# Regrouping the TensorE blocks between the score banks of an attention stage, and the order of products inside a bank

## The chip, the cores and the metric

The kernel runs on one core of a Trainium2 chip. The metric is the device time of one execution in microseconds; smaller is better. All times below are of that core.

## What is computed

A block in macaron form over x of shape (8, 512, 128), in float32: half a mixture-of-experts layer, attention, and half the same mixture-of-experts layer again, each on the layer-normalised x and added to it.

```python
x = x + 0.5 * ffn(layernorm(x))     # 8 experts of 128x128, top 2 by gate score, relu
x = x + attn(layernorm(x))          # 16 heads of 8 channels, rotary, causal
x = x + 0.5 * ffn(layernorm(x))

q = cos * q + rotate_half(q) * sin  # k the same
scores = einsum('bhqd,bhkd->bhqk', q, k) / sqrt(8)
scores = where(causal, scores, -inf)
out = einsum('bhqk,bhkd->bhqd', softmax(scores), v)   # then out @ Wo.T
```

## The kernel before

There are five streams of instructions, one for each engine, written out by hand with semaphores; nothing is scheduled by a planner. What an engine does comes in the order in which its block of code says it, and an engine that waits holds up all that stands behind.

The attention stage (between the two mixture-of-experts stages) works through 8 sequences (`half`, `par`), each in four **slots** t = 0 to 3 of four heads (`slot` in each engine's block), each slot in ten **iterations** k. Queries and keys are stored as sums of three bfloat16 parts. Steps t = 0 and 1 of a sequence stand in rows 0 to 63 of the stacks `qst` and `kst` and t = 2 and 3 in rows 64 to 127 (`row_tile`), so that products of two steps can use two halves of TensorE's array at once.

Scores are computed twice. The **score bank** (S, `s_products`, L449) holds queries by keys, and VectorE takes the row maxima from it (`maxima`, L985, mask and maximum in one instruction, with a read of the result behind it). The **transposed bank** (ST, `st_products`, L457) holds keys by queries with the maxima already subtracted through extra rows of the stacks; ScalarE takes its exponential to `prob` (`exponential`, L732). The score banks run 22 iterations ahead (`LEAD`), so TensorE's iteration k of a slot issues ST bank k of this slot and the score bank of iteration (k + 2) of a later step (`both_banks`). Both kinds of a bank are 512 columns, in one or two products. ST banks alternate between two PSUM banks, and a bank waits for the exponential of two banks before. Score banks go round three PSUM banks by `S_USES`; the one of iteration 9 uses that of iteration 7, the one of iteration 7 that of iteration 5, the others one that VectorE emptied earlier.

```python
S_USES = (0, 1, 2, 0, 1, 2, 0, 1, 2, 1)
pe.wait_ge(s_taken, n + 1 + S_FREE - S_SINCE[k])     # in s_waits
```

Between the banks TensorE does the rest of the attention:

- `max_transpose` (L501), at k = 3: the maxima of the next step, split in three parts by GpSimd (`split_maxima`, L1146 to L1153), are transposed; ScalarE copies them at k = 4 (`take_max`, L740) and SyncE stores them into the stack.
- `weighted` (L514): the weighted sums of the slot before, in four blocks j = 0 to 3 (512, 384, 256 and 128 queries wide, eight matmuls each), at k = 3, 5, 7, 9. The first waits for GpSimd's causal selects (L1136) of that slot; behind the last, after iteration 9's exponential, ScalarE empties the bank (`take_weighted`, L744).
- `to_tokens` (L524): transposes the sums of two slots before, at k = 1 (3 for t = 2). VectorE then divides by the row sums (`normalised`, L994 and L996) behind its own iteration 1.
- Once a sequence, in the slot t = 1 that follows it: `to_channels` (L325) at k = 5, ScalarE's copy (`take_channels`, L748) at k = 7, `output` (L534, the product with Wo) at k = 8; VectorE adds it to x (`add_output`, L1005) at t = 2 ahead of its iteration 0. The four operations share one PSUM bank with `to_tokens`.

In an iteration TensorE issues the ST product, the score product, then the second of each where there are two.

Of the kernel before, what the change touches and what calls it, by code (L numbers as in the profile page):

```python
# [57 lines left out]
def build(nc, x_in, w_q, w_qs, w_k, w_ks, w_v, w_o, w_gate, b_gate, w1_in, b1_in, w2_in, b2_in,  # L58
          cos_in, sin_in, mask_in, ident_in, pad_in, b2_rows_in, out):
    ctx = ExitStack()  # L60
    with ctx:
# [91 lines left out]
        s_psum, s_taken = sem("s_psum"), sem("s_taken")  # L153
# [20 lines left out]
        S_USES = (0, 1, 2, 0, 1, 2, 0, 1, 2, 1)  # L174
        S_SINCE = [next(d for d in range(1, BANKS) if S_USES[(k - d) % BANKS] == S_USES[k]) for k in range(BANKS)]
        S_FREE = max(S_SINCE)
        MAX_AT = 3

        NORM_AT, XT_AT, V_AT, ROTATE_AT, FIRST_MAX_AT = 2, 5, 7, (9, 12), 14
        MAX_STEP = LEAD // BANKS - 1  # L180
# [10 lines left out]
        def moved(half, par, t, steps):  # L191

            dw, t = divmod(t + steps, STEPS)
            dh, par = divmod(par + dw, 2)
            return half + dh, par, t
# [6 lines left out]
        def exists(half, par, t, k=0):  # L202

            return not isinstance(half, int) or 0 <= 2 * half + par < B
# [115 lines left out]
        def _(pe):  # L320
# [164 lines left out]
            def both_banks(here, ahead, k):  # L485

                here_products, ahead_products = st_products(*here, k), s_products(*ahead)
                st_waits(*here, k)
                st_last = next(here_products)
                s_waits(*ahead)  # L490
                s_last = next(ahead_products)
                st_more, s_more = next(here_products, None), next(ahead_products, None)
                (st_more or st_last).then_inc(st_psum, 1)
                (s_more or s_last).then_inc(s_psum, 1)

            def max_transpose(half, par, t):
                step = STEPS * (2 * half + par) + t
# [21 lines left out]
            def to_tokens(half, par, t):  # L519
                w = 2 * half + par  # L520
                pe.wait_ge(pv_taken, STEPS * w + t + 2)
                pe.wait_ge(out_taken, 6 * w + t + 1)
                for c in range(C):
                    last = nc.tensor.transpose(t1[:, c * P:(c + 1) * P], o_t[:, c * P:(c + 1) * P], ident[:])  # L524
                last.then_inc(out_psum, 1)

            def to_channels(half, par):
                pe.wait_ge(out_taken, 6 * (2 * half + par) + 5)
                transposes(t1, o_tok).then_inc(out_psum, 1)
# [8 lines left out]
            def slot(half, par, t, beside=None):  # L538


                here, newest = (half, par, t), moved(half, par, t, MAX_STEP)
                behind, out_of = moved(half, par, t, -1), moved(half, par, t, -2)
                for k in range(BANKS):
                    ahead = scores_ahead(half, par, t, k)
                    if exists(*here) and exists(*ahead):
                        both_banks(here, ahead, k)
                    elif exists(*here):
                        st_bank(*here, k)
                    elif exists(*ahead):
                        s_bank(*ahead)  # L550
                    if k == (3 if t == 2 else 1) and exists(*out_of):
                        to_tokens(*out_of)
                    if k == MAX_AT and exists(*newest):
                        max_transpose(*newest)
                    if k in (3, 5, 7, 9) and exists(*behind):
                        weighted(*behind, k // 2 - 1)
                    if t == 1 and exists(*out_of):
                        if k == 5:
                            to_channels(*out_of[:2])
                        elif k == 8:  # L560
                            output(*out_of[:2])
                    if k == 5 and beside:
                        beside()

# [5 lines left out]
            for n in range(LEAD):  # L570
                t, k = divmod(n, BANKS)
# [41 lines left out]
        def _(act):  # L613
# [136 lines left out]
            def slot(half, par, t, beside=None):  # L750
                here, newest = (half, par, t), moved(half, par, t, MAX_STEP)
                behind, out_of = moved(half, par, t, -1), moved(half, par, t, -2)
                for k in range(BANKS):
                    if exists(*here):
                        exponential(*here, k)
                    if k == MAX_AT + 1 and exists(*newest):
                        take_max(*newest)
                    if k == 7 and t == 1 and exists(*out_of):
                        take_channels(*out_of[:2])
                    if k == 7 and beside:  # L760
                        beside()
                if exists(*behind):
                    take_weighted(*behind)
# [35 lines left out]
        def _(dve):  # L799
# [208 lines left out]
            def slot(half, par, t, beside=None):  # L1008
                out_of = moved(half, par, t, -2)
                done = moved(half, par, t, -3)  # L1010
                for k in range(BANKS):
                    if k == 0 and t == 2 and exists(*done):
                        add_output(*done[:2])
                    ahead = scores_ahead(half, par, t, k)
                    if exists(*ahead):
                        maxima(*ahead)
                    if k == 1 and exists(*out_of):
                        normalised(*out_of)
                if beside:
                    beside()  # L1020
# [236 lines left out]
```

## Time and profile before

| | |
|---|---|
| median of 3 runs (range) | 601.82 us (600.3 to 602.18) |
| the profiled execution: its time, its span | 606.54 us, 604.8 us |
| TensorE matmul busy, of the span | 549.5 us, 91% |
| VectorE | 504.4 us, 83% |
| ScalarE | 366.6 us, 61% |
| GpSimd | 242.9 us, 40% |
| attention stage, steady part | some 195 to 440 us |
| VectorE's maxima (L985), 512 instructions | 234.8 us, 523 ns each |
| ScalarE's exponentials (L732), 320 | 182.3 us, 600 ns each |
| TensorE's weight loads for the score products (L449), 512 | 34.4 us, 96 ns each |
| TensorE's weighted sums (L514), 1024 matmuls | 96.8 us, 453 ns each |

The profile is one execution as the hardware profiler recorded it. PE is TensorE's matmuls, DVE VectorE, ACT ScalarE, POOL GpSimd, SPq SyncE's DMA issue. A matmul's end is modelled, and matmuls overlap, so a busy TensorE isn't one at its peak; what counts is when the next one starts. In the timeline, alike instructions in a row are merged into one line with their count.

### The profile page before, as it was taken

The page shows a single profiled execution, that of the slowest core. Times are in us where ns is not written, and L with a number is a line of the kernel's source. Part 1 is how long each engine was busy: PE and PEld are TensorE (multiplying, and loading weights), DVE is VectorE, ACT ScalarE, POOL GpSimd, SP SyncE. Part 2 cuts the span into 40 slices and gives each one's busy share as a digit, 9 for nine tenths or more (in the row PEclk, how much of TensorE's full clock was granted, in tenths as well). Part 3 has the DMA queues.
Part 4 walks back from the last instruction along what each step waited for, and adds up shares of the span by engine and source line. Part 5 has one row for each costly group of instructions (what it writes and reads, how often), then busy time and mean ns, then how long its engine had stood idle before and what let it go on. Part 6 is the DMA issues. An engine that isn't in the chain of part 4 may idle for free.

```text
span 604.8 us, 15182 instructions
## 1 busy us (share of the span) xinstructions
PE 549.5 (91%) x4144; PEld 329.0 (54%) x4144; DVE 504.4 (83%) x2219; ACT 366.6 (61%) x708; POOL 242.9 (40%) x495
## 2 busy tenths in 40 slices
PE   1999999999977989999989989999988999999997
PEld 1877887888842223333333333333322388888886
DVE  4799888988888899898989999898971278888886
ACT  3555656655421677776776767676756555555552
POOL 2126654665446445444444544355432311111110
PEclk9999999999966699999999999999978899999999
DMA  8601011151340112111111112110000000000001
GB/s 238 127 2 44 11 52 52 52 105 52 94 115 15 53 43 56 56 47 37 55 54 44 44 47 54 43 41 25 2 4 2 1 1 19 18 17 17 17 19 35
DMA packets 24958, 27.42 MB, mean 45 GB/s; under 512 B 6224, under 2 KB 20560, under 8 KB 24784
## 3 DMA queue, kind: packets, MB, share of 16 engines
q1 hardware_dynamic: 22544, 25.78, 16.4%
q10 hardware_dynamic: 2368, 1.12, 0.7%
q8 instruction: 17, 0.28, 0.2%
q14 instruction: 29, 0.24, 0.1%
HBM read 18.10 MB, written 8.39 MB: 44 GB/s over the span
## 4 chain that ended last, share of the span: by engine, by line
PE 52%; DVE 29%; issue 10%; ACT 6%; POOL 1%; DMA 1%; DVEq 1%; SPq 0%; ACTq 0%; POOLq 0%
PE bank L360 14%; DVE bank L985 13%; PE bank L514 6%; PE bank L346 5%; PE bank L457 5%; PE bank L348 5%; PE bank L347 5%; DVE row_max L985 4%; PE bank L449 3%; ACT prob L732 3%; PE bank L325 3%; DVE acc L904 2%; PE bank L524 2%; DVE x L904 1%; PE bank L534 1%
## 5 line engine op out<-in xcount | busy, mean ns | idle before, releaser
L985 DVE CUSTOM_DVE_ANT_0 bank<-bank,mask 128x512 f32<-128x512 f32 (+3 forms) x512 | 234.8, 523 | 20.4 <-PE bank L449 19.5
L732 ACT ACTIVATE prob<-bank 128x512 f32<-128x512 f32 x320 | 182.3, 600 | 84.7 <-PE bank L457 77.2
L1136 POOL TENSOR_SCALAR_AFFINE_SELECT prob<-prob 128x256 f32<-128x256 f32 x256 | 100.1, 409 | 142.0 <-ACT prob L732 141.9
L449 PE MATMUL bank<-kst,qst 61*128 61x512 bf16 (+3 forms) x512 | 125.5, 319 | 15.5 <-DVE row_max L985 10.3
L457 PE MATMUL bank<-qst,kst 64*128 64x512 bf16 (+3 forms) x512 | 124.9, 313 | 8.9 <-ACT prob L732 7.9
L904 DVE SCALAR_TENSOR_TENSOR acc<-bank,weight,acc 128x128 f32<-128x128 f32 x384 | 111.4, 344 | 23.1 <-PE bank L360 20.8
L656 ACT ACTIVATE hidden<-bank,b 128x512 f32<-128x512 f32 x96 | 65.9, 691 | 63.1 <-PE bank L348 62.2
L360 PEld LDWEIGHTS bank<-w,hidden 128*128 128x128 f32 x768 | 98.0, 191 | 10.5 <-issue 2.2
L360 PE MATMUL bank<-w,hidden 128*128 128x128 f32 x768 | 102.7, 277 | 0.4 <-DVE acc L904 0.4
L457 PEld LDWEIGHTS bank<-qst,kst 64*128 64x128 bf16 x512 | 40.9, 95 | 108.5 <-ACT prob L732 74.7
L514 PE MATMUL bank<-prob,v_win 128*9 128x512 f32 (+3 forms) x1024 | 96.8, 453 | 1.1
L985 DVE DVE_READ_ACCUMULATOR2_ANT row_max<- 128x1 f32 x512 | 72.3, 141 | 0.0
L346 PE MATMUL bank<-xt_f_hi,w_lo 128*128 128x512 f32 x128 | 59.8, 467 | 3.5 <-DVE b L949 1.8
L449 PEld LDWEIGHTS bank<-kst,qst 61*128 61x128 bf16 x512 | 34.4, 96 | 37.0 <-DVE row_max L985 31.4
L347 PE MATMUL bank<-xt_f_hi,w_hi 128*128 128x512 f32 x128 | 51.0, 399 | 0.0
L348 PE MATMUL bank<-xt_f_lo,w_hi 128*128 128x512 f32 x128 | 51.0, 398 | 0.0
L1062 POOL TENSOR_TENSOR ln_f_rstd<-ln_f_var,minus_half 128x4 f32<-128x4 f32 x16 | 16.6, 1041 | 65.6 <-DVE ln_f_var L815 65.6
L1069 POOL TENSOR_TENSOR xt_f_lo<-xt_f,xt_f_hi 128x512 fp32r<-128x512 f32 x16 | 20.5, 1284 | 48.0 <-ACT xt_f_hi L627 48.0
L360 PEld LDWEIGHTS bank<-w,prob 128*128 128x128 f32 x256 | 32.5, 191 | 7.8 <-DVE acc L904 6.1
L360 PE MATMUL bank<-w,prob 128*128 128x128 f32 x256 | 34.9, 279 | 1.3 <-DVE acc L904 1.0
L514 PEld LDWEIGHTS bank<-prob,v_win 128*9 128x9 f32 x1024 | 15.9, 88 | 30.4 <-issue 27.5
L1083 POOL TENSOR_TENSOR prob<-prob 128x512 f32<-128x512 f32 x16 | 20.5, 1280 | 29.1 <-DVE prob L879 29.1
(101 smaller groups left out, 706.8 us busy)
## 6 DMA issues: line engine op xcount, KB each, us to landing
qk_parts_dram<-qk_parts SPq DMA_DIRECT2D x48, 128.0 KB, 2.3
qst<-qk_parts_dram SPq DMA_DIRECT2D x64, 64.0 KB
kst<-qk_parts_dram SPq DMA_DIRECT2D x32, 96.0 KB
kst<-qk_parts_dram SPq DMA_DIRECT2D x32, 64.0 KB
qst<-qk_parts_dram SPq DMA_DIRECT2D x64, 32.0 KB
out<-x SPq DMA_DIRECT2D x8, 256.0 KB, 2.3
kst<-qk_parts_dram SPq DMA_DIRECT2D x32, 32.0 KB
x<-in_x SPq DMA_DIRECT2D x2, 256.0 KB, 4.5
```

The source lines that it names most:

```text
L346: nc.tensor.matmul(dst, w("lo"), xt("hi"), start=True, stop=False)
L347: nc.tensor.matmul(dst, w("hi"), xt("hi"), start=False, stop=False)
L348: return nc.tensor.matmul(dst, w("hi"), xt("lo"), start=False, stop=True)
L360: last = nc.tensor.matmul(pb[e % 2][:, c * P:(c + 1) * P], hidden[e % len(hidden)][:, c * P:(c + 1) * P], w2[:, e, :], start=True, stop=True)
L449: yield nc.tensor.matmul(sm[S_USES[k]][:, col:col + width], qst[par][rows, h, i * P:(i + 1) * P], kst[par][rows, h, 0:width], start=True, ...
L457: yield nc.tensor.matmul(st[k % 2][:, col:col + width], kst[par][rows, h, j * P:(j + 1) * P], qst[par][rows, h, j * P:T], start=True, stop ...
L514: last = nc.tensor.matmul(pv[32 * hh:32 * hh + VW, j * P:T], v_win[:, par, j, HG * t + hh, :], prob[t % 2][:, at:at + width], start=(j == ...
L656: nc.scalar.activation(hidden[e % len(hidden)], pa[e % 2][:, :], ACT.Relu, bias=b1[:, e:e + 1]).then_inc(ffn[f]["h"], 1)
L732: nc.scalar.activation(prob[t % 2][:, k * T:(k + 1) * T], st[k % 2][:, :], ACT.Exp, scale=SCALE).then_inc(st_taken, 1)
L904: last = nc.vector.scalar_tensor_tensor(out=acc[:, c, :] if e < E - 1 else here, in0=pb[e % 2][:, c * P:(c + 1) * P], scalar=weight[:, par ...
L985: last = nc.vector.tensor_tensor_reduce(out=scores, in0=scores, in1=mask[:, T - width:T], scale=1.0, scalar=NEG, op0=ALU.add, op1=ALU.max, ...
L1136: nc.gpsimd.affine_select(out=out, in_=out, compare_op=ALU.is_ge, fill=0.0, base=0, pattern=pattern, channel_multiplier=-1).then_inc(causa ...
```

## The change

It moves work between iterations, on TensorE, VectorE and ScalarE, and adds or removes no instruction:

- the weighted sums come in three blocks: j = 0 at k = 3 as before, j = 1 at k = 5 (6 for t = 2), j = 2 and 3 together at k = 8;
- `to_tokens` stands directly in front of j = 1, and VectorE's `normalised` behind its iteration 5 (6);
- `to_channels` stands behind j = 3 at k = 8 of t = 1, ScalarE's copy behind iteration 9 instead of 7;
- `output` moves to t = 2, k = 2, ahead of the transpose of the maxima, and `add_output` from VectorE's iteration 0 to 3;
- in a bank with two products of each kind the order is ST, S, S, ST instead of ST, S, ST, S, and the score bank is reported first.

```diff
-        MAX_AT = 3
+        MAX_AT, OUT_AT, LAST_SUMS_AT = 3, (5, 5, 6, 5), 8
@@ both_banks
-                st_more, s_more = next(here_products, None), next(ahead_products, None)
+                s_more = next(ahead_products, None)
+                st_more = next(here_products, None)
+                (s_more or s_last).then_inc(s_psum, 1)
                 (st_more or st_last).then_inc(st_psum, 1)
-                (s_more or s_last).then_inc(s_psum, 1)
@@ slot of TensorE
-                behind, out_of = moved(half, par, t, -1), moved(half, par, t, -2)
+                behind, out_of, done = (moved(half, par, t, -n) for n in (1, 2, 3))
-                    if k == (3 if t == 2 else 1) and exists(*out_of):
-                        to_tokens(*out_of)
+                    if t == 2 and k == 2 and exists(*done):
+                        output(*done[:2])
                     if k == MAX_AT and exists(*newest):
                         max_transpose(*newest)
-                    if k in (3, 5, 7, 9) and exists(*behind):
-                        weighted(*behind, k // 2 - 1)
-                    if t == 1 and exists(*out_of):
-                        if k == 5:
-                            to_channels(*out_of[:2])
-                        elif k == 8:
-                            output(*out_of[:2])
+                    if k == OUT_AT[t] and exists(*out_of):
+                        to_tokens(*out_of)
+                    if exists(*behind):
+                        for j in {MAX_AT: (0,), OUT_AT[t]: (1,), LAST_SUMS_AT: (2, 3)}.get(k, ()):
+                            weighted(*behind, j)
+                    if t == 1 and k == LAST_SUMS_AT and exists(*out_of):
+                        to_channels(*out_of[:2])
@@ slot of ScalarE
-                    if k == 7 and t == 1 and exists(*out_of):
+                    if k == 9 and t == 1 and exists(*out_of):
                         take_channels(*out_of[:2])
@@ slot of VectorE
-                    if k == 0 and t == 2 and exists(*done):
+                    if k == 3 and t == 2 and exists(*done):
                         add_output(*done[:2])
-                    if k == 1 and exists(*out_of):
+                    if k == OUT_AT[t] and exists(*out_of):
                         normalised(*out_of)
```

How the order moves, at the two places that the prediction speaks of. First TensorE, slot t = 3 of the first sequence, from the second half of iteration 7 to the end of iteration 9 (bank2, bank3 and bank7 are the score banks, bank0 and bank1 the transposed ones, bank4 the weighted sums). Before:

```order
L449 MATMUL bank3<-kst1,qst1 128x256
L514 MATMUL bank4<-prob0,v_win 9x256 x4
L457 MATMUL bank0<-qst0,kst0 128x384
L449 MATMUL bank2<-kst1,qst1 128x512
L457 MATMUL bank0<-qst0,kst0 128x128
L457 MATMUL bank1<-qst0,kst0 128x256
L449 MATMUL bank3<-kst1,qst1 128x128
L457 MATMUL bank1<-qst0,kst0 128x256
L449 MATMUL bank3<-kst1,qst1 128x384
L514 MATMUL bank4<-prob0,v_win 9x128 x4
```

And with the change (the line numbers are one higher from there on):

```order
L457 MATMUL bank1<-qst0,kst0 128x128
L457 MATMUL bank0<-qst0,kst0 128x384
L449 MATMUL bank2<-kst1,qst1 128x512
L457 MATMUL bank0<-qst0,kst0 128x128
L515 MATMUL bank4<-prob0,v_win 9x256 x4
L515 MATMUL bank4<-prob0,v_win 9x128 x4
L457 MATMUL bank1<-qst0,kst0 128x256
L449 MATMUL bank3<-kst1,qst1 128x128
L449 MATMUL bank3<-kst1,qst1 128x384
L457 MATMUL bank1<-qst0,kst0 128x256
```

The last two sums stand together in front of iteration 9, and its two score products side by side between the two transposed ones. Second VectorE, around the normalisation of slot t = 3; before, between the maxima of iterations 1 and 2:

```order
L985 ISA bank2,row_max<-bank2,mask 128x384
L985 ISA row_max 128x1
L994 RECIPROCAL o_rcp<-bank6 128x16
L996 TENSOR_TENSOR o_tok<-bank6,o_rcp 128x4x32
L985 ISA bank3,row_max<-bank3,mask 128x256
```

And with the change, between those of iterations 5 and 6:

```order
L986 ISA bank3,row_max<-bank3,mask 128x512
L986 ISA row_max 128x1
L995 RECIPROCAL o_rcp<-bank6 128x16
L997 TENSOR_TENSOR o_tok<-bank6,o_rcp 128x4x32
L986 ISA bank7,row_max<-bank7,mask 128x128
```

The two instructions have moved past the maxima of four banks.

## Rows read from the trace of the kernel before

**Rows 1.** Stretches view, one sequence: length, busy time of PE, PEld, DVE, ACT, POOL, clock, DMA.
```profile
300.31:334.82 34.51, 31.73 (x289) 11.66 (x289) 31.92 (x138) 24.77 (x50) 16.24 (x50) 1.00 0.17 48
```

**Rows 2.** Waits view, 235 to 440 us: total us, times, longest.
```profile
DVE bank L985 <- PE bank L449: 11.4, 27, 1.0
```

**Rows 3.** Timeline of VectorE, slot t=3: start, length, instruction, idle time before it.
```profile
328.48 0.30 DVE L985 CUSTOM_DVE_ANT_0 bank<-bank,mask 128x128 f32<-128x128 f32 x1
...
331.39 0.14 DVE L985 DVE_READ_ACCUMULATOR2_ANT row_max<- 128x1 f32 x1
...
334.50 0.25 DVE L994 RECIPROCAL o_rcp<-bank 128x16 f32<-128x16 f32 x1
...
334.99 0.42 DVE L985 CUSTOM_DVE_ANT_0 bank<-bank,mask 128x256 f32<-128x256 f32 x1
...
336.65 0.30 DVE L985 CUSTOM_DVE_ANT_0 bank<-bank,mask 128x128 f32<-128x128 f32 x1 [0.15 <-PE bank L449]
```

**Rows 4.** Timeline of TensorE, from iteration 9 of slot t=3 to L501 of t=0.
```profile
331.59 0.23 PE L449 MATMUL bank<-kst,qst 61*128 61x128 bf16 x1
331.65 0.27 PE L457 MATMUL bank<-qst,kst 64*128 64x256 bf16 x1
331.77 0.32 PE L449 MATMUL bank<-kst,qst 61*128 61x384 bf16 x1
332.02 0.41 PE L514 MATMUL bank<-prob,v_win 128*9 128x128 f32 x8
...
332.80 0.39 PE L449 MATMUL bank<-kst,qst 61*128 61x128 bf16 x2
...
334.82 0.22 PE L501 MATMUL bank<-ident_bf,max_parts 128*48 128x128 bf16 x1 [0.17 <-issue]
```

**Rows 5.** Timeline of ScalarE in the same stretch.
```profile
331.58 0.60 ACT L732 ACTIVATE prob<-bank 128x512 f32<-128x512 f32 x1 [0.59 <-PE bank L457]
332.07 0.59 ACT L732 ACTIVATE prob<-bank 128x512 f32<-128x512 f32 x1
332.55 0.59 ACT L744 COPY xt_a<-bank 128x512 f32<-128x512 f32 x1
```

**Rows 6.** Timeline of GpSimd in the same stretch.
```profile
332.34 1.13 POOL L1136 TENSOR_SCALAR_AFFINE_SELECT prob<-prob 128x256 f32<-128x256 f32 x3 [1.57 <-ACT prob L732]
333.41 0.20 POOL L1146 CAST max_parts<-row_max 128x16 bf16<-128x16 f32 x1
```

**Rows 7.** Timeline of VectorE and TensorE in slot t=1, and VectorE's two anchors behind it.
```profile
309.95 0.38 PE L449 MATMUL bank<-kst,qst 61*128 61x512 bf16 x1
310.25 0.83 PE L514 MATMUL bank<-prob,v_win 128*9 128x384 f32 x8
310.33 0.30 DVE L985 CUSTOM_DVE_ANT_0 bank<-bank,mask 128x128 f32<-128x128 f32 x1
311.02 0.66 PE L325 MATMUL bank<-ident,o_tok 128*128 128x128 f32 x4
311.60 0.39 PE L457 MATMUL bank<-qst,kst 64*128 64x512 bf16 x1
...
313.64 1.16 PE L534 MATMUL bank<-w_o,ln_a_xn 128*128 128x128 f32 x8 [0.26 <-ACT ln_a_xn L748]
314.73 0.28 PE L457 MATMUL bank<-qst,kst 64*128 64x256 bf16 x1
315.54 0.30 DVE L985 CUSTOM_DVE_ANT_0 bank<-bank,mask 128x128 f32<-128x128 f32 x1 [1.03 <-PE bank L449]
...
320.56 0.33 DVE L985 CUSTOM_DVE_ANT_0 bank<-bank,mask 128x128 f32<-128x128 f32 x1
...
344.73 0.30 DVE L985 CUSTOM_DVE_ANT_0 bank<-bank,mask 128x128 f32<-128x128 f32 x1 [0.22 <-PE bank L449]
```

**Rows 8.** The end of the stage: TensorE's timeline, then the stretches view of its slot t=1.
```profile
448.21 0.27 PE L501 MATMUL bank<-ident_bf,max_parts 128*48 128x128 bf16 x1 [1.18 <-POOL max_parts L1153]
448.20:461.30 13.10, 11.13 (x72) 4.05 (x72) 4.88 (x20) 7.83 (x17) 4.04 (x13) 0.76 0.02 4
```

## Prediction

> **What bounds the kernel now.** The change touches only the attention stage, so I read the stretches view for one sequence of that stage first [rows 1]: in 34.5 us VectorE is busy for 31.92 and TensorE for 31.73, at full clock, ScalarE for 24.77. Two engines are nearly full, so the question is which of them waits for the other, and where. The waits view names the bank that VectorE lacks [rows 2]. Over 205 us VectorE waited 11.4 us, in 27 pieces, for a bank of scores. So I followed one slot (four heads, ten iterations k) along the timelines of the four engines. The anchor is D, the moment VectorE takes up the maxima of iteration 4; it comes at 328.48 in the slot t=3 and at 336.65 in the next one, and VectorE had stood idle 0.15 us before the second [rows 3]. Between the two D's a closed chain runs, and every link of it ends when the next begins:
> - D to X, 3.11 us. VectorE works through iterations 4 to 7 without a pause and reads out the last maximum at 331.39 plus 0.14 [rows 3]; TensorE's scores of iteration 9 (L449) start at X = 331.59, 0.06 later [rows 4]. They have to wait for that read-out, because iterations 7 and 9 share one of the three score banks.
> - X to the exponential of iteration 9, 0.48 us: the transposed bank's second half starts at 331.65 and runs 0.27 [rows 4], the exponential at 332.07 [rows 5].
> - From there to the transpose of the maxima (L501), 2.75 us. GpSimd's three selects run from 332.34, 0.36 apart, its split of the maxima from 333.41, and L501 starts at 334.82, 1.41 after the split began [rows 4, 6]. ScalarE meanwhile empties the weighted sums (332.55) and computes two more exponentials [rows 5].
> - L501 to the next D, 1.83 us: the first weighted block, the bank of iteration 4, and VectorE takes it up [rows 3, 4].
>
> The sum is 8.17 us, the slot's length. The four D's of a sequence, 310.33, 320.56, 328.48, 336.65 and then 344.73, are 10.23 (t=1), 7.92 (t=2), 8.17 (t=3) and 8.08 (t=0) apart [rows 3, 7]: 34.40 us.
>
> **The change part by part.** *Fewer blocks on TensorE.* Between banks TensorE switches to 32-bit blocks. A bank's 512 columns take 0.21 us at 2.4 GHz and a block starts 0.30 after the bank in front of it (309.95 to 310.25), so going in costs about 0.1; the blocks of 384 and of 128 columns are busy for 0.83 and 0.41 us [rows 4, 7], 0.21 per 128 columns, and the first holds up what follows for 0.77, 310.25 to 311.02, so 0.14 of it is not columns. Before, a sequence has 20 blocks, after it 13. The transposes that followed a weighted block did so after the same 0.77 [rows 7], so joining may save only the entry: 7 x 0.1 to 7 x 0.24, or 0.7 to 1.7 us per sequence. It is on the path only where TensorE is what VectorE waits for. From D to X it isn't: after the change TensorE has 0.58 of transposes (311.02 to 311.60 for four of the same form) and 0.77 of sums [rows 7] behind iteration 5, then three banks, then the joined last two sums (0.43 + 0.21 + 0.13), and so reaches iteration 9 about 3.4 to 3.6 us after D. VectorE gives the bank back at 3.6, as follows. I take nothing for the blocks.
>
> *VectorE's normalisation moves from behind iteration 1 to behind iteration 5 (6 for t=2).* It takes 0.49 us, from 334.50 to 334.99 [rows 3]. Where it was, it lay in front of the 0.15 that VectorE stood idle anyway; the chain did not pass through it. Where it goes, it lies between D and X. D to X grows from 3.11 to 3.60, and the idle time in front of the next D grows instead. The transposes that it waits for move with it; they start where a block starts now, 0.08 before D (310.25 against 310.33 in t=1) [rows 7], and end 0.5 after it, while iterations 4 to 7 fill 3 us of VectorE, so iteration 5's maxima end later and this adds no wait. Nor do the others that move: the output's addition goes to iteration 3, in front of D, where VectorE will be idle; no DMA is issued elsewhere in the order, and SyncE's loads wait for counts that grow as before. Bounds: 0 if TensorE came to X later anyway, 0.49 if not; I take 0.49.
>
> *The inner pair of products.* In four of ten banks the order becomes st, s, s, st. In slots t=1 and t=3 iteration 9 has both kinds in the same rows of the array, so they run one after another: the second st starts 0.16 (384 columns) later and the scores 0.12 earlier. The exponential then starts at X + 0.06 + 0.16 + 0.27 + 0.05 = 0.54 instead of 0.48: +0.06, and I take the same for t=0 and 2. VectorE is busy when those scores come, so the 0.12 is worth nothing. Two score products already stand side by side in iteration 1, and 128 + 384 columns finish there in 0.39 us, hardly more than the 0.32 of the longer one [rows 4]: I price the adjacency at 0. The Trainium skill's page TensorE: Matmul & The Clock Gate (Part 3, The mechanism) says that a weight load overlaps running matmuls only when it goes to another row group, which speaks against putting two of one group together. By that rule each such pair would show a load, 96 ns in this profile, and one pair a slot lies on the chain, 27 x 0.096 = 2.6 us in all, 613 where the row gives 610.
>
> *The last two sums one iteration earlier.* Iteration 8's exponential no longer comes just before iteration 9's, so two of GpSimd's three selects are done by then. The third link becomes 0.59 (the exponential) + 0.16 (to the select: iteration 8's ends at 331.58 + 0.60, the select starts at 332.34) + 0.36 + 1.41 = 2.52 us [rows 5, 6]: -0.23. It can't shrink further, since TensorE's iteration 3 waits for the second exponential after the copy of the sums, three steps of 0.48 (332.07 to 332.55) and its own 0.6 behind iteration 9's, 2.04, and needs its own 0.4.
>
> So in slots t=0, 2 and 3: 0.49 + 0.06 - 0.23 = **+0.32 us**.
>
> *Slot t=1 to t=2.* Before, it holds the channel transposes (0.58) and the output product, 1.09 us [rows 7], both inside iterations 5 to 9, and VectorE stood idle 1.03 us at iteration 9 for it [rows 7]. After: token transposes and sums from D - 0.08, 0.58 + 0.77, bring TensorE to bank 6 at D + 1.27; its exponential runs from D + 1.66 to 2.26, bank 8 waits for that and takes 0.5, as its kinds share a row group, to D + 2.85; joined sums 0.77 and channel transposes 0.58, to D + 4.2; iteration 9, both kinds in one row group, gives its exponential at D + 4.85. Now ScalarE has two copies in a row, channels and sums: exponential 9, the two copies and exponential 0 follow about 0.48 apart (as 332.07 to 332.55 [rows 5]), and exponential 0, 0.6 long, ends at D + 6.9. Iteration 2 waits for it, then the output product (0.30 behind the bank, 1.09), iteration 3 at D + 8.35, L501 0.33 later (0.21 of columns, 0.1 to get in), 1.83 to the next D: 10.5 against 10.23, **+0.28**. Output and channels still cost a good 2 us; they have moved to where ScalarE's bubble stands. Bounds for this term: -0.5 if the product hides in the bubble, +1.0 if both banks behind it wait too.
>
> *Sum.* A sequence: 3 x 0.32 + 0.28 = 1.24 us. Six sequences run in full: 7.4. The first has the normalisation in its last two slots only, 0.64; of the last only t=0 still has scores ahead, 0.32. Together 8.4. The profiled execution took 606.54 us, so it would be 614.9; the median of the runs shown, 601.82, is 4.7 lower, and I put the same 8.4 on that: **610 us**. About 0.3% (1.8 us) is what a measurement of this kernel can tell from no change.
>
> **The rivals.** *Faster: TensorE is the bound, and the normalisation hides.* If TensorE's blocks, not the shared bank, decide when X comes, the 1.7 us of saved switches comes off some seven sequences: 12, so 590 us. It decides from the point where TensorE reaches iteration 9 later than D + 3.6, as it does in t=1 now. For it: most of VectorE's idle time in a sequence is in t=1, behind TensorE. Against it: in t=3 L449 starts 0.06 us after VectorE's read-out. Chance 0.17.
> *No change.* The 0.49 is partly covered by TensorE coming late to X, and the 0.23 stays: 602 us. Chance 0.09.
> *The clock falls.* In the last sequence TensorE stood idle 1.18 us before L501 at 448.21, and in the next stretch the granted clock was 0.76, part of it at 1.2 GHz; that slot took 13.1 us [rows 8] instead of 10.2. After the change TensorE has gaps of about 0.5 and 1.2 us at the end of each t=1. Should the clock fall there in each of six sequences: 6 x 2.9 = 17 on top, 627 us. Against it: in the sequence of [rows 1], with pauses of its own, it was 1.00. The Trainium skill's same page (section Why this matters for your kernels) asks for matmuls without idle gaps, since the clock goes back to half after them; it points the same way. Chance 0.06.
> *Weight loads show.* The pair in iteration 9 waits for its second load, 2.6 us in all: 613 us. Against it stands the pair in iteration 1 [rows 4]. Chance 0.04.
> My forecast has the remaining 0.64.
>
> **How the numbers follow.** 610 is the forecast's. Its own range, from the bounds of the t=1 term (6 x -0.8 to 6 x +0.7) and 0.1 us on each of some 21 other slots, is 603 to 617. To leave out no more than 2 in 10, the range has to take in no change and a part of the faster case: 598 to 618. Slower holds the forecast, the falling clock and the weight loads, 0.74; same 0.09; faster 0.17.
>
> **What would show it.** Right: D to X of 3.6 us in slots t=0, 2, 3, with the normalisation inside; VectorE idle 0.6 us or more in front of each D, slots of 8.3 to 8.5 us, one of 10.5, a sequence of 35.6; TensorE's scores of iteration 9 still start right behind VectorE's read-out of iteration 7. Wrong: X set by TensorE's own blocks, or a sequence under 34.4 us with VectorE's idle time below 2 us.

## The result, and the profile after

The changed kernel takes 646.36 us (median of 4 runs, 645.12 to 653.08), the kernel before 602.0 (median of 4): a ratio of 1.0746, 95% interval 1.0683 to 1.0808. It is slower, as forecast, but by 44 us and not by 8; the range ended at 618. The profiled execution has a span of 645.0 us, against 604.8.

The page of the changed kernel: busy time by engine, then the span in 40 slices, with the granted clock of TensorE in tenths.

```profile
span 645.0 us, 15179 instructions
PE 558.5 (87%) x4144; PEld 341.7 (53%) x4144; DVE 507.6 (79%) x2219; ACT 366.2 (57%) x708; POOL 244.2 (38%) x495
...
PEclk9999999999876999889788898888887799999999
```

VectorE, ScalarE and GpSimd are as busy as before to some 3 us. TensorE is busy for 9 us more with the same 4144 matmuls, and the clock row, which before was full through the steady part of the attention stage, now shows mostly sevens and eights from slice 17 to slice 32. The Trainium skill (Trainium Kernel Development and Optimization, Performance Expectations) calls matmul busy time a bad measure, as matmuls are pipelined; this pair of profile pages agrees: the busy time rose, and no work was added.

The stretches view of the changed kernel (length, then busy time of PE, PEld, DVE, ACT, POOL, clock, DMA): the steady part, the sequence up to 258.5 us, the one behind it, and the stretch ahead of the first fall of the clock and the one in it.

```profile
215.00:440.00 225.00, 187.69 (x1627) 74.66 (x1625) 183.69 (x776) 139.83 (x278) 91.61 (x276) 0.90 0.15 42
221.80:258.50 36.70, 30.05 (x291) 12.04 (x289) 32.51 (x138) 24.71 (x50) 16.41 (x50) 1.00 0.17 46
258.50:299.70 41.20, 34.43 (x290) 14.05 (x289) 32.60 (x138) 24.79 (x50) 16.36 (x50) 0.88 0.14 41
264.40:267.70 3.30, 2.29 (x19) 0.81 (x19) 3.13 (x16) 3.04 (x6) 1.93 (x8) 1.00 0.18 50
268.00:271.00 3.00, 3.00 (x18) 1.18 (x18) 1.80 (x9) 1.23 (x3) 1.15 (x3) 0.50 0.00 0
```

So there are two losses. One sequence ran at full clock, in 36.7 us instead of 34.5 [rows 1]; VectorE does the same 32 to 33 us of work in both. The next one takes 41.2 us, at a mean clock of 0.88; in the stretch behind the fall it is 0.50, which is the lower of the two levels, 1.2 GHz. From there on the clock fell three times in a sequence: behind the pauses at the end of t=3, of t=0 and of t=1, and not behind that of t=2. What TensorE did before the first fall, in its timeline:

```profile
264.36 0.38 PE L449 MATMUL bank<-kst,qst 61*128 61x512 bf16 x1
265.21 0.39 PE L457 MATMUL bank<-qst,kst 64*128 64x512 bf16 x1 [0.47 <-ACT prob L733]
265.29 0.39 PE L449 MATMUL bank<-kst,qst 61*128 61x128 bf16 x2
266.19 0.33 PE L457 MATMUL bank<-qst,kst 64*128 64x384 bf16 x1 [0.51 <-ACT prob L733]
...
267.07 0.23 PE L502 MATMUL bank<-ident_bf,max_parts 128*48 128x128 bf16 x1
267.32 1.52 PE L515 MATMUL bank<-prob,v_win 128*9 128x512 f32 x8
```

Between iteration 9 and iteration 2 it waits twice for ScalarE, 0.47 and 0.51 us, with one bank between. In the kernel before, the last weighted block (332.02) [rows 4] and the token transposes stood here, from its timeline:

```profile
333.27 0.65 PE L524 MATMUL bank<-ident,xt_a 128*128 128x128 f32 x4
```

Behind the pause the first weighted block takes 1.52 us; at full clock it took 1.04 (258.65, below). Waits of this length did not bring the fall every time: in the sequence at full clock TensorE waited 1.00 us in the pause behind t=1 and 0.45 and 0.51 behind t=2, and the clock stayed up.

```profile
248.18 0.33 PE L457 MATMUL bank<-qst,kst 64*128 64x384 bf16 x1 [1.00 <-ACT prob L733]
...
256.62 0.39 PE L457 MATMUL bank<-qst,kst 64*128 64x512 bf16 x1 [0.45 <-ACT prob L733]
...
257.60 0.33 PE L457 MATMUL bank<-qst,kst 64*128 64x384 bf16 x1 [0.51 <-ACT prob L733]
```

So these pauses are where the clock falls, but which of them is followed by a fall these rows don't tell.

And the chain of the prediction at full clock, slot t=2: VectorE's timeline, then TensorE's, then ScalarE's at iteration 9.

```profile
251.71 0.30 DVE L986 CUSTOM_DVE_ANT_0 bank<-bank,mask 128x128 f32<-128x128 f32 x1 [0.59 <-PE bank L449]
...
253.86 0.25 DVE L995 RECIPROCAL o_rcp<-bank 128x16 f32<-128x16 f32 x1
...
254.15 0.29 DVE L997 TENSOR_TENSOR o_tok<-bank,o_rcp 128x128 f32<-128x128 f32 x1
254.58 0.43 DVE L986 CUSTOM_DVE_ANT_0 bank<-bank,mask 128x256 f32<-128x256 f32 x1
...
260.21 0.30 DVE L986 CUSTOM_DVE_ANT_0 bank<-bank,mask 128x128 f32<-128x128 f32 x1 [0.43 <-PE bank L449]
```

```profile
252.65 0.66 PE L525 MATMUL bank<-ident,xt_a 128*128 128x128 f32 x4
253.23 0.83 PE L515 MATMUL bank<-prob,v_win 128*9 128x384 f32 x8
254.00 0.33 PE L457 MATMUL bank<-qst,kst 64*128 64x384 bf16 x1
...
255.51 0.23 PE L449 MATMUL bank<-kst,qst 61*128 61x128 bf16 x1
...
258.49 0.24 PE L502 MATMUL bank<-ident_bf,max_parts 128*48 128x128 bf16 x1
258.65 1.04 PE L515 MATMUL bank<-prob,v_win 128*9 128x512 f32 x8
```

```profile
255.97 0.60 ACT L733 ACTIVATE prob<-bank 128x512 f32<-128x512 f32 x1 [0.42 <-PE bank L457]
```

D is 251.71, X 255.51, iteration 9's exponential 255.97, L502 258.49, the next D 260.21: links of 3.80, 2.98 and 1.72 us, 8.50 in all, with idle time of 0.59 and 0.43 in front of the D's [rows 3 and 7 had 0.15 to 0.22]. But the normalisation, 253.86, does not explain the 3.80 alone: VectorE takes up iteration 7 only at 254.58, 0.43 after the second of the two instructions began (254.15), because TensorE issued that bank at 254.00, behind its block of transposes and sums.

### The profile page after: what moved, and what is told of

Read it like the earlier page. It is cut to its first block, busy times and chain, and to the rows that moved or that the text cites. A ratio compares the mean times of both kernels' runs of the same rounds, so it can differ in the third digit from the quotient of the medians.

```text
span 645.0 us, 15179 instructions
## 1 busy us (share of the span) xinstructions
PE 558.5 (87%) x4144; PEld 341.7 (53%) x4144; DVE 507.6 (79%) x2219; ACT 366.2 (57%) x708; POOL 244.2 (38%) x495
## 4 chain that ended last, share of the span: by engine, by line
PE 67%; DVE 13%; ACT 11%; issue 7%; POOL 1%; DVEq 1%; DMA 1%; ACTq 0%; POOLq 0%
PE bank L515 14%; PE bank L360 13%; PE bank L457 11%; ACT prob L733 7%; PE bank L346 5%; PE bank L348 4%; PE bank L449 4%; PE bank L347 4%; PE bank L525 3%; PE bank L325 3%; PE bank L535 2%; ACT xt_a L745 2%; DVE acc L905 2%; DVE bank L986 1%; DVE x L905 1%
## 5 line engine op out<-in xcount | busy, mean ns | idle before, releaser
L449 PE MATMUL bank<-kst,qst 61*128 61x512 bf16 (+3 forms) x512 | 121.9, 329 | 7.7 <-DVE row_max L986 4.7
L515 PE MATMUL bank<-prob,v_win 128*9 128x512 f32 (+3 forms) x1024 | 99.6, 487 | 2.0 <-POOL prob L1137 1.0
L449 PEld LDWEIGHTS bank<-kst,qst 61*128 61x128 bf16 x512 | 35.1, 97 | 19.8 <-DVE row_max L986 12.9
L515 PEld LDWEIGHTS bank<-prob,v_win 128*9 128x9 f32 x1024 | 18.8, 90 | 26.5 <-issue 16.1
L621 ACT ACTIVATE ln_f_xn<-x,ln_f_shift,ln_f_rstd 128x128 f32 (+1 forms) x64 | 26.4, 485 | 10.2 <-DVE ln_f_shift L825 10.2
```

What stands on the lines that cost most here:

```text
L449: yield nc.tensor.matmul(sm[S_USES[k]][:, col:col + width], qst[par][rows, h, i * P:(i + 1) * P], kst[par][rows, h, 0:width], start=True, ...
L515: last = nc.tensor.matmul(pv[32 * hh:32 * hh + VW, j * P:T], v_win[:, par, j, HG * t + hh, :], prob[t % 2][:, at:at + width], start=(j == ...
```

## The experiments

The diffs of this section are shortened: the kernels that ran hold the iterations in small tables, with the same effect. In this table a slot is the time from one transpose of the maxima (L501) to the next, read from each kernel's timeline in one of its sequences at full clock where it has one; t is the slot it begins in. "Clock" is the granted clock from 215 to 440 us; slots and clock are those of the profiled execution. The ratio is to the kernel before as it ran beside each kernel, with medians from 602.0 to 605.02 us.

| kernel | us | ratio to before, 95% | clock | slots t=3, 0, 1, 2 |
|---|---|---|---|---|
| before | 602.0 | | 1.00 | 8.17, 7.99, 10.18, 8.07 |
| changed, falling clock | 646.36 | 1.0746 (1.0683 to 1.0808) | 0.90 | 8.59, 9.88, 13.74, 8.71 |
| changed, its one sequence at full clock | | | 1.00 | 8.71, 8.71, 10.82, 8.50 |
| 1 idle products | 621.03 | 1.0256 (1.0229 to 1.0282) | 1.00 | 8.59, 8.41, 10.76, 8.50 |
| 2 tokens back | 612.90 | 1.0122 (1.0083 to 1.0160) | 0.98 | 8.00, 7.92, 10.17, 8.61 |
| 3 four sums | 628.96 | 1.0413 (1.0350 to 1.0475) | 0.93 | 8.75, 8.43, 10.05, 8.50 |
| 4 joined sums alone | 607.29 | 1.0037 (1.0016 to 1.0059) | 1.00 | 7.86, 7.79, 10.52, 7.95 |
| 5 order alone | 604.23 | 1.0011 (0.9979 to 1.0043) | 1.00 | 8.11, 7.95, 10.08, 8.09 |
| 6 idle products, late normalisation | 621.61 | 1.0296 (1.0232 to 1.0359) | 1.00 | 8.59, 8.41, 10.75, 8.50 |
| 7 output alone | 606.27 | 1.0054 (1.0020 to 1.0088) | 1.00 | 8.11, 7.98, 9.92, 8.15 |
| 8 output in the pause | 601.67 | 0.9948 (0.9920 to 0.9975) | 1.00 | 8.17, 7.99, 9.67, 7.82 |
| 9 normalisation alone | 623.51 | 1.0334 (1.0292 to 1.0376) | 0.96 | 8.43, 8.56, 10.17, 8.50 |
| 10 as 6, four sums | 617.27 | 1.0249 (1.0202 to 1.0297) | 1.00 | 8.50, 8.48, 10.05, 8.54 |
| 11 output in the pause, joined sums | 598.68 | 0.9930 (0.9898 to 0.9962) | 1.00 | 7.85, 7.83, 9.87, 7.70 |
| 12 as 11, idle products at the end | 597.51 | 0.9917 (0.9878 to 0.9955) | 1.00 | 7.84, 7.79, 9.87, 7.70 |
| 13 idle products, tokens back | 611.77 | 1.0134 (1.0090 to 1.0179) | 1.00 | 8.25, 8.06, 10.00, 8.76 |

**1. Is it the clock?** Products that nobody needs fill the pause of the changed kernel.

```diff
+                    if k in (0, 1) and exists(*behind):
+                        for _ in range(8):
+                            nc.tensor.matmul(t0[:, P:2 * P], ident_bf[:], ident_bf[:], start=True, stop=True)
```

> The changed kernel with eight idle 128-column bfloat16 products added behind the banks of iterations 0 and 1, into columns of a PSUM bank that nobody reads (they compute nothing that is used). Theory A (the pauses that the change opens on TensorE between iteration 9 and iteration 3 let its clock fall to half, and that is two thirds of the loss; the rest is the longer chain at full clock): the clock stays at 2.4 GHz from 215 to 440 us, a sequence takes 36.5 us, and the time is 612 to 620 us. Theory B (the loss is the longer chain of waits itself, and the clock falls where TensorE waits anyway): 640 to 650 us, as without them, or more.

The clock held, and 25 of the 44 us are gone, although TensorE has 16 more products in every slot. The stretches view of this kernel:

```profile
215.00:440.00 225.00, 208.81 (x2171) 96.02 (x2170) 199.56 (x845) 152.27 (x303) 99.61 (x300) 1.00 0.16 43
```

So the fall of the clock is no symptom: it costs some 4.5 us a sequence (41.2 against 36.7). What is left, 16 us over the 605.02 of the kernel before beside it, is the longer chain at full clock, a sequence of 36.3 to 37.1 us. Theory A; its upper bound of 620 is missed by 1 us.

**2. What empties the pause?** The token transposes and the normalisation go back behind iteration 1, but for t=2.

```diff
-        MAX_AT, OUT_AT, LAST_SUMS_AT = 3, (5, 5, 6, 5), 8
+        MAX_AT, OUT_AT, LAST_SUMS_AT = 3, (1, 1, 6, 1), 8
```

(The weighted block j = 1, which shares this table in the changed kernel, stays at 5, and at 6 for t=2.)

> The changed kernel with the token transposes and VectorE's normalisation back behind iteration 1 in the slots t=0, 1 and 3 (t=2 stays at 6, where the output product is in the way). Theory A: TensorE has work again in iteration 1, the clock holds but for t=2, VectorE has no normalisation between D and X in three slots: 8.0 us a slot there, 8.4 to 8.5 in t=2, 10.4 in t=1, 600 to 608 us. Theory B: only the 0.5 us of three slots comes back, 21 slots, so 630 to 638 us. Theory C (the output product behind the two copies in a row is what opens the pauses): 635 to 645 us.

34 us come back. The slots t=3 and 0 are shorter than before, and from 215 to 440 us the clock falls only behind t=1, in three sequences of six; those take 36.1 to 36.8 us, the others 34.7 to 35.0. Theories B and C fall; A's 608 was 5 us too low, for these falls.

**3.** The sums in four blocks again, third at iteration 7, fourth at 9.

```diff
-                        for j in {MAX_AT: (0,), OUT_AT[t]: (1,), LAST_SUMS_AT: (2, 3)}.get(k, ()):
+                        for j in {MAX_AT: (0,), OUT_AT[t]: (1,), 7: (2,), 9: (3,)}.get(k, ()):
```

> The changed kernel with the weighted sums in four blocks again, the third at iteration 7 and the fourth at 9; everything else as changed. Theory A: the last block stands in the pause behind iteration 9 again (0.34 us of work); if that is enough the clock holds and the time is 614 to 622 us with slots of 8.6 us, if not it falls less often, 625 to 640 us. Theory B: no better than the changed kernel, 645 to 655 us, since three more switches a slot are added.

17 us come back. With the last block in the pause again the clock falls nine times from 215 to 440 us instead of 13, not never. In the sequence without a fall 35.7 us are left of 36.7, and most of that is in t=1, 10.05 instead of 10.82.

**4. and 5.** The other way round, one part of the change in the kernel before. First the last two sums together at iteration 8:

```diff
-                    if k in (3, 5, 7, 9) and exists(*behind):
-                        weighted(*behind, k // 2 - 1)
+                    if exists(*behind):
+                        for j in {3: (0,), 5: (1,), 8: (2, 3)}.get(k, ()):
+                            weighted(*behind, j)
```

> The kernel before with one part of the change alone: the last two weighted sums together at iteration 8. Theory A: the selects of iteration 8 are done earlier and L501 comes 0.23 us sooner in each slot where nothing else is late, 594 to 600 us, unless the pause behind iteration 9, now without its block, lets the clock fall: then 610 to 630 us. Theory B (no clock effect): 594 to 600 us.

No gain, against both theories: t=3, 0 and 2 are 0.1 to 0.3 us shorter, as the earlier selects should make them, and t=1, where sums, output product and their waits now stand in one place, is 0.35 longer. A sequence of the steady part is some 0.1 us shorter in all; where the 0.4% of the whole comes from isn't shown. The clock held in the profiled execution: with the token transposes in place, the pause can do without the last block. Then the order alone (the diff of `both_banks` above):

> The kernel before with the order of products alone: ST, S, S, ST in a bank with two of each. My reading of the rows: +0.06 us a slot at most, so the ratio to before lies between 1.000 and 1.005. If weight loads of one row group showed: +2.6 us, 1.004. If the earlier scores helped VectorE: -0.1 us a slot, 0.995.

No difference that can be measured, and by the slots, from 0.1 us shorter to 0.03 longer, no sign of the 0.06 us a slot of the prediction. Two products of one row group side by side cost nothing that shows: the 2.6 us of the rival, 0.1 a slot, lie at the upper end of this interval, and no slot is longer by that much. The Trainium skill (TensorE: Matmul & The Clock Gate, Part 3, The mechanism) lets a weight load overlap running matmuls only where the row group differs; whether the load was hidden here or paid for by the earlier scores no run decides.

**6. Which of the two in D to X?** With the clock held by the idle products of run 1, the normalisation behind iteration 8, where it can't delay the read-out of iteration 7; the transposes stay.

```diff
-                    if k == OUT_AT[t] and exists(*out_of):
+                    if k == (8, 5, 8, 8)[t] and exists(*out_of):
                         normalised(*out_of)
```

> The changed kernel with the idle products of the first fill run, and VectorE's normalisation behind its iteration 8 instead of 5 or 6 in the slots t=0, 2 and 3, so that it lies behind the read-out of iteration 7 that X waits for; the transposes stay where the change puts them. If the normalisation inside D to X is what lengthens the chain at full clock: slots of 8.0 to 8.2 us for t=0, 2 and 3 instead of 8.5 to 8.8, a sequence of 35.0 to 35.3 instead of 36.5, 609 to 613 us. If TensorE's blocks set X: 618 to 622 us, no gain.

Nothing comes back: my main term falls. VectorE's timeline of this kernel in a slot, D = 297.77, then TensorE's:

```profile
297.77 0.30 DVE L990 CUSTOM_DVE_ANT_0 bank<-bank,mask 128x128 f32<-128x128 f32 x1
...
299.15 0.14 DVE L990 DVE_READ_ACCUMULATOR2_ANT row_max<- 128x1 f32 x1
299.70 0.30 DVE L990 CUSTOM_DVE_ANT_0 bank<-bank,mask 128x128 f32<-128x128 f32 x1 [0.41 <-PE bank L450]
...
301.19 0.14 DVE L990 DVE_READ_ACCUMULATOR2_ANT row_max<- 128x1 f32 x1
```

```profile
297.73 0.66 PE L526 MATMUL bank<-ident,xt_a 128*128 128x128 f32 x4
298.31 0.83 PE L516 MATMUL bank<-prob,v_win 128*9 128x384 f32 x8
299.08 0.39 PE L458 MATMUL bank<-qst,kst 64*128 64x512 bf16 x1
...
300.15 0.33 PE L458 MATMUL bank<-qst,kst 64*128 64x384 bf16 x1 [0.42 <-ACT prob L737]
...
300.69 0.84 PE L516 MATMUL bank<-prob,v_win 128*9 128x256 f32 x16
...
301.58 0.38 PE L450 MATMUL bank<-kst,qst 61*128 61x128 bf16 x2
```

Where the normalisation was, VectorE now waits: it is through with iteration 5 at 299.15, and bank 6, issued behind the block of 1.35 us, comes at 299.70, D + 1.93. That is when the normalisation ended, too, in run 1, whose VectorE and TensorE in the same slot were, with D = 296.68:

```profile
296.68 0.30 DVE L990 CUSTOM_DVE_ANT_0 bank<-bank,mask 128x128 f32<-128x128 f32 x1 [0.43 <-PE bank L450]
...
298.60 0.30 DVE L990 CUSTOM_DVE_ANT_0 bank<-bank,mask 128x128 f32<-128x128 f32 x1
...
300.10 0.14 DVE L990 DVE_READ_ACCUMULATOR2_ANT row_max<- 128x1 f32 x1
```

```profile
300.49 0.38 PE L450 MATMUL bank<-kst,qst 61*128 61x128 bf16 x2
```

In run 6 TensorE goes on late: bank 8 waits for the exponential of the late bank 6 (0.42), the joined sums follow, and X is 301.58, D + 3.81, 0.25 after VectorE's read-out. In run 1 it is the same: the read-out ends at D + 3.56, X is D + 3.81. So two paths of nearly the same length run from D to X, and in t=3 TensorE's comes last; taking VectorE's away shows nothing. Two runs test that.

**9. The normalisation alone.** Tokens back as in 2, the normalisation left behind iteration 5.

> The changed kernel with the token transposes back behind iteration 1 in t=0, 1 and 3 as in the run with the tokens back, but VectorE's normalisation left where the change puts it, behind iteration 5. Theory D (two paths of nearly equal length lead from D to X: TensorE's block of transposes and sums, which keeps bank 6 from VectorE until D + 1.9, and VectorE's own normalisation, which ends at about the same time; taking away one shows nothing): the normalisation alone still lengthens the chain, 8.3 to 8.5 us in t=0 and 3 where the run with both back has 7.9 to 8.1, and 616 to 624 us. Theory E (only TensorE's block counts): 7.9 to 8.1 us as there, 611 to 615 us.

Theory D. At full clock t=3 and t=0 take 8.43 and 8.56 us, where the run with both back has 8.00 and 8.11 in the same sequence. D is 272.52, and here the release by VectorE decides; its timeline and TensorE's X:

```profile
273.90 0.25 DVE L996 RECIPROCAL o_rcp<-bank 128x16 f32<-128x16 f32 x1
...
275.88 0.14 DVE L987 DVE_READ_ACCUMULATOR2_ANT row_max<- 128x1 f32 x1
```

```profile
276.08 0.23 PE L450 MATMUL bank<-kst,qst 61*128 61x128 bf16 x1 [0.31 <-DVE row_max L987]
```

276.08 is D + 3.56, 0.06 behind the read-out, with TensorE idle for 0.31: the 3.60 of the prediction.

**10. The block alone, with less work behind it.** As 6, the sums in four blocks.

> The run with idle products and the late normalisation, with the sums in four blocks again, so that the last block (0.34 us) is no longer between D and X. Theory D: VectorE still lacks bank 6 until D + 1.9 because of the block of transposes and sums behind bank 5, and reaches the read-out of iteration 7 at D + 3.5, so little changes: 8.4 to 8.7 us in t=0, 2, 3 and 618 to 623 us. If the amount of TensorE's work between D and X counts, wherever it stands: 8.2 to 8.3 us and 612 to 616 us.

In t=0, 2 and 3 little changes, 0.1 to 0.2 us, as theory D has it: X is D + 3.62 in t=3 instead of 3.81. Only t=1 is 0.7 shorter, and with it the time falls 1 us under theory D's bound. In t=0, 2 and 3 the place where the block stands counts more than the amount of work in D to X. In t=1 the 0.6 us that the change cost at full clock come back by this, and also by run 2 (10.17), where the sums stay joined.

**7. and 8. The output product.** First as the change moves it, without the rest (diff: `to_channels` at k = 8 and `take_channels` behind 9 of t=1, `output` and `add_output` at k = 2 and 3 of t=2, tokens of t=2 at 6).

> The kernel before with the channel transposes at iteration 8 of t=1, ScalarE's copy of them behind its iteration 9, the output product at iteration 2 of t=2 and its addition at iteration 3, as the change has them; the token transposes and the normalisation of t=2 at 6, since the output product is in their way; sums in four blocks and the order in a bank as before. If the two copies in a row and the product behind them open the pause: the clock falls in some of the sequences behind t=1, 608 to 620 us. If the pause needs the missing last block and the missing token transposes too: the clock holds, 602 to 606 us, t=1 10.2 to 10.5 us and t=2 8.5 us.

The clock held in the steady part of the profiled execution, and a sequence takes 34.2 to 34.5 us, no more than before; t=1 gains a little. That execution, with a span of 602.3 us against 604.8, doesn't show the 0.5%. But three of the ten executions, of 607.69 to 609.59 us, had a mean clock of 0.952 to 0.957, where the others had 0.965 or 0.966: in those the clock was at its lower level for longer, and no trace shows where. So moving the product is harmless where the clock holds, and it doesn't always hold. Then the same product into the place in t=2 where the pause is already and no token transposes stand:

```diff
-                        elif k == 8:
-                            output(*out_of[:2])
+                    if t == 2 and k == 1 and exists(*done):
+                        output(*done[:2])
```

(`add_output` goes to VectorE's iteration 2 of t=2, `normalised` of t=2 to 3.)

> The kernel before with one step moved: the output product goes from iteration 8 of t=1 to iteration 1 of t=2, where TensorE waits for ScalarE anyway and has no token transposes; channel transposes and their copy stay at iterations 5 and 7, the addition goes to VectorE's iteration 2 and the normalisation of t=2 to 3, behind the transposes of t=2. If what the pause costs is TensorE standing idle between iterations 9 and 2: t=1 to t=2 falls from 10.2 to 9.2 us, six or seven sequences, 594 to 598 us, at full clock. If ScalarE's chain behind iteration 9 is the bound whatever TensorE does there, or the product delays iteration 2 by its whole length: 600 to 604 us.

t=1 and t=2 are 0.5 and 0.25 us shorter, 33.6 to 33.9 us a sequence. The whole is 0.5% faster, but 601.67 us lies where I had expected it with no gain in the pause (600 to 604), not at 594 to 598.

**11. and 12.** This and the joined sums of run 4, which are now apart from the output product; then idle products in the last sequence.

> The kernel with the output product in the pause of t=2, and the last two weighted sums joined at iteration 8. From the two runs with one part each: 33.65 us a sequence for the first, and L501 up to 0.3 us sooner in t=3 for the second, whose loss of 0.37 in t=1 came from joined sums and output product in one place, which are apart here: 33.0 to 33.3 us a sequence, 594 to 599 us. If the pause needs the last block to hold the clock: falls in the steady part and over 605 us.

598.68 us, 0.7% faster than before, at 33.2 to 33.9 us a sequence, a little over the expected: t=1 is 9.87 where run 8 has 9.67, so a part of what the joined sums cost t=1 stays with the output product apart.

> The same with seven idle products behind iterations 0 to 2 and 7 to 9 of the last sequence's slots t=1 to 3, where no score bank is left to compute and the clock falls in every run so far (they write PSUM columns that nobody reads). If the falls there cost time: the last slots return from 13 to 15 us towards 10, 3 to 5 us less than the kernel without them. If they cost nothing, because ScalarE and VectorE set the pace there: no difference within 1 us.

597.51 us, 0.8% faster than before (0.9878 to 0.9955), the best of all. The clock no longer falls at the end: from 440 to 475 us it is 1.00 against 0.80 in run 11 and in the kernel before, and the last slot t=1 takes 12.05 us instead of the 14.17 of run 11. That buys 1 us, less than the 3 to 5 I expected; the intervals of 11 and 12 overlap.

**13. Do the two causes make up the whole?** Tokens and normalisation back as in 2, and the idle products as in 1.

> The changed kernel with the token transposes and the normalisation back behind iteration 1 (t=0, 1, 3), and the idle products in iterations 0 and 1 as well. If the loss is the sum of two things, the two paths from D to X that both moves lengthen and the clock that falls in the emptied pause, both are gone here but for t=2: slots of 8.0 us in t=0 and 3, 8.5 in t=2, 10.2 in t=1, 34.7 to 35.0 us a sequence without a fall of the clock from 215 to 440 us, 604 to 608 us. If something else of the change costs as well (the output product behind the two copies, the order in a bank): above 610 us.

No: 611.77, and sequences of 35.1 to 35.6 us. Idle products and token transposes now stand in the same iteration, and slots t=3, 0 and 2 are 0.25, 0.14 and 0.15 us longer than in the sequences of run 2 that kept their clock without any (34.70). So the fill isn't free where the pause is already filled, and this run can't close the sum. Run 2's own full-clock sequences come nearer: of the 2.1 to 2.3 us a sequence some 0.3 are left. They are what remains of the 0.4 to 0.5 of t=2, where the transposes stayed at iteration 6 (8.50 to 8.61 against 8.07), since t=3 and t=0 are shorter than before.

## Why the prediction was wrong

- **The sign was right, the loss at full clock was undersized.** A closed chain from D to D does set the slot, and its third link moved as worked out: 2.52 us were forecast from iteration 9's exponential to L501, and 255.97 to 258.49 is 2.52. But a sequence grew by 2.1 to 2.3 us, not by 1.24, and with the clock held the loss was 16 us (run 1), not 8.4.
- **The step that failed there** is "From D to X it isn't ... I take nothing for the blocks". TensorE's arrival at iteration 9, put at D + 3.4 to 3.6, is D + 3.81 in t=3 of run 1, where VectorE gives the bank back at D + 3.56, as worked out (3.60): I had let bank 8 follow bank 7 in t=0, 2 and 3, and had written only for t=1 that it waits for the exponential of bank 6. And the same late block holds bank 6 back from VectorE until D + 1.9, so the 0.49 us of the normalisation were hidden in that wait. Against run 2, the block alone costs t=3 and t=0 0.4 to 0.6 us (run 6), the normalisation alone 0.35 to 0.45 (run 9), and both together 0.5 to 0.6 (run 1).
- **The step that failed for the time** is the weighing of the falling clock. The rival had the right place, the pauses behind a slot, and too small a chance (0.06), too small a price (17 us on top; some 25 by run 1) and too few pauses: I looked for them behind t=1 alone, where the two copies are, and the clock fell behind t=3 and t=0 as well. The token transposes and the last weighted block are what filled those pauses before, and with the transposes back the clock fell behind t=1 alone (run 2); I priced their move by what they cost in their new place and not by what they did in the old one. The Trainium skill's rule that I named (TensorE: Matmul & The Clock Gate, Why this matters for your kernels) asks for matmuls without idle gaps. It points at the right place, but the length of a gap doesn't decide here: the clock stayed up behind one of 1.00 us (248.18) and fell behind 0.47 and 0.51, where I had counted on gaps of 0.5 and 1.2 us behind t=1 alone.
- **What held:** fewer blocks on TensorE save nothing by themselves (run 4: no gain), with the sums joined t=3, 0 and 2 are 0.1 to 0.3 us shorter (run 4; 0.23 was forecast for the earlier selects), the order in a bank is worth nothing measurable (run 5), and the move of the addition lengthens no sequence (run 7). The t=1 term, +0.28, came out at +0.6 at full clock (10.82 against 10.18), inside its bounds.

## What to carry to other kernels

Work that stands in a pause of the engine that has to stay busy is cheap and can do a second job: here it kept the clock up. Ask of each piece that is moved not only what it delays where it goes, but what is left where it was. And when a chain has two paths of nearly the same length between the same two points, undoing one part shows nothing: test each alone, from the other side.

## What the runs showed of the hardware

- With the same matmuls, a pause split in two waits of about half a microsecond, each behind a few tenths of work, was followed by half clock (264 to 268 us), while two like them at 256.62 and 257.60 us and one of 1.00 us at 248.18 were not; 16 products of 128 columns in that pause kept the clock full for 225 us and made the kernel 25 us faster.
- The weighted block of 512 columns takes 1.04 us at full clock and 1.52 where the clock fell during it.
- The order of products inside a bank, 0.06 us a slot on paper, made no difference that can be measured (run 5: 1.0011, 0.9979 to 1.0043).
- Idle products cost nothing that shows in the pause without token transposes (a sequence of 36.3 to 37.1 us in run 1, 36.7 at full clock without them) and cost 0.14 to 0.25 us a slot in t=3, 0 and 2 where these stood there as well (run 13, against run 2).
